# Graph layer on 32 batches: the column sum first in each pair, new orders on all engines, and an earlier flag and last correction

### Which function is being tuned?

```python
x, adj = ...                       # x: 32 x 256 x 1024, adj: 256 x 256, f32
h = jnp.maximum(_layernorm(x, axis=-1), 0.0)
x = x + _L0_gnn_ref(h, adj, L0_gnn_b1, adj, L0_gnn_b2)

def _L0_gnn_ref(x, W1, b1, W2, b2):        # K = 8, W1 = W2 = adj
    adj = _construct_adj(x, K)     # top 9 of the outer product of the mean vector, first dropped,
    xr = jnp.swapaxes(x, 1, 2)     # made symmetric, diagonal set to 1
    h = jax.nn.relu(_gc(xr, adj, W1, b1))
    h = _gc(h, adj, W2, b2)
    return jnp.swapaxes(h, 1, 2)

def _gc(x, adj, W, b):
    deg = adj.sum(axis=2, keepdims=True)
    h = x @ W.T + b
    return jnp.einsum('bij,bjh->bih', adj / deg, h)
```

### What was edited?

In each pair, the column sum becomes DVE's first operation, and the other operations of DVE, ACT and POOL are put in a new order, in the openings too. PE gets 90 and 60 small matmuls into a spare bank in its opening. The correction of the last batch is computed ahead of the last turn of the unrolled pairs (`last_tops`, `last_delta`, `last_fix`), and the flag is computed and loaded in the last turn (`find_least`, `keep_least`); SyncE loads it before it waits for the stores. `copy_sums` now waits for the count of signs of the pair before.

```diff
         def general_sync(sp):
+            general = load_least(sp)
             for i in range(XS):
                 sp.wait_ge(x_stored[i], 16 * (B // XS + (NH if i == XS - 1 else 0)))
-            with sp.If_ne(load_least(sp), 0):
+            with sp.If_ne(general, 0):
...
# ScalarE (ACT)
             def pair(s):
-                count_positive(s, 0)
                 norm_h(s, 3, 0)
                 norm_h(s, 3, 1)
                 high_h(s, 3, 0)
+                high_h(s, 3, 1)
                 relu_half(s, 0, 0)
-                high_h(s, 3, 1)
                 relu_half(s, 0, 1)
                 high_r(s, 0, 0)
                 high_r(s, 0, 1)
+                count_positive(s, 0)
+                copy_sums(s, 2)
                 relu_tops(s, 0)
-                copy_sums(s, 2)
-                norm_h(s, 4, 0)
-                norm_h(s, 4, 1)
                 relu_tops(s, 1)
-                high_h(s, 4, 0)
                 relu_half(s, 1, 0)
                 high_r(s, 1, 0)
                 relu_half(s, 1, 1)
+                norm_h(s, 4, 0)
                 high_r(s, 1, 1)
+                norm_h(s, 4, 1)
+                high_h(s, 4, 0)
                 high_h(s, 4, 1)
 
             def opening():
...
                 norm_h(one, 2, 1)
+                act.wait_ge(consts_loaded, 48)
+                nc.scalar.activation(w_hi[:], w_t[:], ACT.Copy).then_inc(w_ready, 1)
                 norm_h(one, 3, 0)
...
-                act.wait_ge(consts_loaded, 48)
-                nc.scalar.activation(w_hi[:], w_t[:], ACT.Copy).then_inc(w_ready, 1)
...
# GpSimd (POOL)
+            def last_fix(s):
+                if isinstance(s.turn, int) and s.k == B:
+                    fix_batch(s, -1)
...
             def pair(s):
+                last_fix(s)
                 low_h(s, 2, 0)
                 low_h(s, 3, 1)
                 fix_tops(s, -2)
+                keep_flag(s, 0)
+                fix_tops(s, -1)
                 power(s, 4)
-                fix_tops(s, -1)
                 gather(s, 2)
-                keep_flag(s, 0)
...
                 first_power(2)
-                first_power(3)
                 pool.wait_ge(w_ready, 1)
                 nc.gpsimd.tensor_tensor(w_lo[:], w_t[:], w_hi[:].bitcast(F32), ALU.subtract).then_inc(w_ready, 1)
                 keep_flag(two, 0)
+                first_power(3)
...
# VectorE (DVE)
                 if isinstance(s.turn, int) and s.k + off == B - 1:
-                    dve.wait_ge(q["fixed"], B)
+                    dve.wait_ge(q["last_fixed"], 1)
...
+            def last_delta(s):
+
+                if isinstance(s.turn, int) and s.k == B - 2:
+                    copy_delta(s, 2)
...
             def pair(s):
+                sum_top(s, 0)
+                out_half(s, -2, 1)
                 low_h(s, 2, 1)
-                out_half(s, -2, 1)
-                sum_top(s, 0)
+                low_h(s, 3, 0)
                 bn(s, 4, 1)
                 small_vectors(s, 0)
-                bn_end(s, 4)
-                low_h(s, 3, 0)
                 copy_delta(s, 0)
                 bn(s, 5, 0)
+                low_r(s, -1, 1)
                 bn(s, 5, 1)
-                low_r(s, -1, 1)
+                find_least(s)
+                low_r(s, 0, 0)
+                out_half(s, -1, 0)
+                top_first(s, 2)
+                bn_end(s, 4)
                 bn_end(s, 5)
-                low_r(s, 0, 0)
-                top_first(s, 2)
+                out_half(s, -1, 1)
                 variance(s, 4)
                 top_drop(s, 2)
-                out_half(s, -1, 0)
+                top_rest(s, 2)
+                top_next(s, 2)
+                keep_least(s)
                 shift(s, 4)
-                top_rest(s, 2)
-                out_half(s, -1, 1)
-                top_next(s, 2)
+                low_r(s, 0, 1)
+                top_find(s, 2)
+                top_clamp(s, 2)
                 fix(s, 0)
-                top_find(s, 2)
-                low_r(s, 0, 1)
-                top_clamp(s, 2)
+                fix(s, 1)
+                last_delta(s)
+                out_half(s, 0, 0)
                 low_r(s, 1, 0)
-                fix(s, 1)
-                out_half(s, 0, 0)
                 bn(s, 6, 0)
...
# TensorE (PE)
+            def last_tops(s):
+                if isinstance(s.turn, int) and s.k == B - 2:
+                    small_product(s, 2)
...
+            def keep_busy(count):
+                for _ in range(count):
+                    nc.tensor.matmul(ps_spare[0:ROWS, 0:2 * ROWS], pick_row[:, 0, :],
+                                     pick_row[:].rearrange("p e n -> p (e n)"), start=True, stop=True)
+
             def opening():
                 one, two = Step(-2), Step(0)
                 pe.wait_ge(consts_done, 1)
+                keep_busy(90)
                 sums(one, 2)
                 sums(one, 3)
+                keep_busy(60)
                 pe.wait_ge(consts_loaded, 48)
                 pe.wait_ge(w_ready, 2)
...
                 second_product(s, 0, 0)
+                last_tops(s)
                 second_product(s, 0, 1)
```

More of the change, by code:

```diff
@@ L172, in gnn_kernel @@
         top_steps idx_ready gathered top_summed top_ready bias_ready r8_steps r8_ready rest_ready delta_ready
-        top_relued m1_done r_made fix_steps rho_ready fix_ready fixed r_hi_ready r_lo_ready m2_half m2_done out_done last_out
+        top_relued m1_done r_made fix_steps rho_ready fix_ready fixed last_fixed r_hi_ready r_lo_ready m2_half m2_done out_done last_out
         flags_ready least_steps least_ready vec_fence pool_fence sp_fence
@@ L220, in general_pool, with general_vector @@
                                             ).then_inc(q["g_std"], 1)
-        def general_vector(dve):
-            dve.wait_ge(ident_loaded, 16)
-            with dve.If_ne(load_least(dve), 0):
+        def general_vector(dve, general):
+            with dve.If_ne(general, 0):
                 with dve.Fori(0, B) as b:
@@ L383, in copy_sums @@
                     act.wait_ge(q["fv_ready"], s.pair(off, plus=1))
+                    if s.has(off - 2, B):
+                        act.wait_ge(q["signed"], s.pair(off - 2, plus=1))
                     nc.scalar.activation(sim[0:2, 0:N], ps_fv[0:2, :], ACT.Copy).then_inc(q["fv_copied"], 1)
@@ L478, in opening @@
                 norm_h(one, 2, 1)
+                act.wait_ge(consts_loaded, 48)
+                nc.scalar.activation(w_hi[:], w_t[:], ACT.Copy).then_inc(w_ready, 1)
                 norm_h(one, 3, 0)
+                high_h(one, 3, 0)
                 norm_h(one, 3, 1)
-                high_h(one, 3, 0)
                 high_h(one, 3, 1)
                 copy_sums(one, 2)
+                norm_h(two, 2, 0)
                 count_positive(two, 0)
-                norm_h(two, 2, 0)
-                act.wait_ge(consts_loaded, 48)
-                nc.scalar.activation(w_hi[:], w_t[:], ACT.Copy).then_inc(w_ready, 1)
+                norm_h(two, 2, 1)
                 high_h(two, 2, 0)
-                norm_h(two, 2, 1)
+                high_h(two, 2, 1)
                 norm_h(two, 3, 0)
                 norm_h(two, 3, 1)
-                high_h(two, 2, 1)
                 high_h(two, 3, 0)
@@ L496, in opening @@
                 copy_sums(two, 2)
+                relu_half(two, 0, 1)
                 high_r(two, 0, 0)
-                relu_half(two, 0, 1)
                 high_r(two, 0, 1)
                 relu_half(two, 1, 0)
+                norm_h(two, 4, 0)
+                relu_half(two, 1, 1)
+                norm_h(two, 4, 1)
+                relu_tops(two, 0)
                 high_r(two, 1, 0)
[L502 to L505, removed]
                 relu_tops(two, 1)
+                high_r(two, 1, 1)
                 high_h(two, 4, 0)
                 high_h(two, 4, 1)
-                high_r(two, 1, 1)
             opening()
@@ L565, in fix_tops, with fix_batch @@
             def fix_tops(s, off):
-                if not s.has(off, B):
-                    return
+                if s.has(off, B) and not (isinstance(s.turn, int) and s.k + off == B - 1):
+                    fix_batch(s, off)
+            def fix_batch(s, off):
                 bb = s.k + off
@@ L580, in fix_tops @@
                                                    delta[:, after, :, e, t:t + 1], ALU.subtract)
-                last.then_inc(q["fixed"], 1)
+                last.then_inc(q["last_fixed" if last_batch else "fixed"], 1)
+            def last_fix(s):
+                if isinstance(s.turn, int) and s.k == B:
+                    fix_batch(s, -1)
             def keep_flag(s, off):
@@ L793, in small_vectors @@
                                         ).then_inc(q["rest_ready"], 1)
+            def last_delta(s):
+                if isinstance(s.turn, int) and s.k == B - 2:
+                    copy_delta(s, 2)
             def copy_delta(s, off):
-                if s.has(off - 2, B):
```

(89 more changed lines are left out.)

### What did one profiled run look like?

One profiled execution on the slowest core, in us unless ns is written; L12 is line 12 of the kernel. 1 busy time (PEld: TensorE's weight loads), 2 busy tenths in 40 slices (PEclk: granted clock), 3 DMA queues, 4 the chain that ended last, 5 costly groups with the idle time before them and its releaser, 6 DMA issues.

```text
span 484.0 us, 7638 instructions
## 1 busy us (share of the span) xinstructions
PE 443.6 (92%) x1928; PEld 340.7 (70%) x1928; DVE 420.8 (87%) x776; ACT 336.3 (69%) x561; POOL 198.9 (41%) x580
## 2 busy tenths in 40 slices
PE   0479799999999999999999999999999999999993
PEld 0267578687777868777777868777786877778882
DVE  6998989999999998999999899999989999867452
ACT  3678859777776968767685976778697777754430
POOL 0140454424445543434545343454545244443122
PEclk9979989999999999999999999999999999999998
DMA  8900026062442707253261716235260622122224
GB/s 303 409 10 2 1 87 241 21 261 87 177 172 87 261 0 263 83 210 137 93 253 47 251 49 248 99 124 223 86 255 6 260 88 103 73 87 88 87 88 177
DMA packets 18329, 67.72 MB, mean 140 GB/s; under 512 B 1408, under 2 KB 1792, under 8 KB 18304
## 3 DMA queue, kind: packets, MB, share of 16 engines
q1 hardware_dynamic: 18304, 67.44, 37.3%
HBM read 33.88 MB, written 33.55 MB: 139 GB/s over the span
## 4 chain that ended last, share of the span: by engine, by line
PE 71%; DVE 17%; issue 6%; ACT 2%; DMA 1%; POOL 1%; SPq 0%; DVEq 0%; POOLq 0%; ACTq 0%
PE ps_main L953 56%; PE ps_fv L1034 12%; DVE h_lo L757 6%; DVE stats L671 4%; DVE x_sb L749 4%; PE ps_top L1015 3%; DMA x_sb<-x_in 1%; ACT h_f L406 1%; DVE h_lo L834 0%; ACT r_f L439 0%; ACT h_hi L416 0%; ACT r_hi L449 0%; POOL x_sb L579 0%; DVE cols L774 0%; DVE x_sb L743 0%
## 5 line engine op out<-in xcount | busy, mean ns | idle before, releaser
L439 ACT ACTIVATE r_f<-ps_main,relu_bias 128x1024 f32<-128x1024 f32 x64 | 71.6, 1118 | 75.4 <-DVE relu_bias L784 44.5
L406 ACT ACTIVATE h_f<-x_sb,neg_mr,rstd 128x1024 f32<-128x1024 f32 x64 | 78.8, 1233 | 49.7 <-DVE neg_mr L709 41.2
L533 POOL TENSOR_TENSOR h_lo<-h_f,h_hi 128x1024 fp32r<-128x1024 f32 x28 | 68.0, 2430 | 84.7 <-ACT h_hi L416 84.3
L579 POOL TENSOR_TENSOR x_sb<-x_sb,delta 128x2 f32 x256 | 70.1, 315 | 75.4 <-DVE x_sb L749 46.8
L749 DVE SCALAR_TENSOR_TENSOR x_sb<-ps_main,bias,x_sb 128x1024 f32<-128x1024 f32 x63 | 80.7, 1280 | 22.2 <-PE ps_main L953 18.1
L765 DVE SCALAR_TENSOR_TENSOR r_lo<-r_f,r,r_hi 128x1024 fp32r<-128x1024 f32 x64 | 82.9, 1295 | 8.0 <-ACT r_hi L449 8.0
L953 PE MATMUL ps_main<-h_hi,w_lo 128*128 128x512 f32 x256 | 83.5, 408 | 6.0 <-POOL w_lo L608 5.5
L671 DVE BATCH_NORM_STATS2 stats<-x_sb 128x6 f32<-128x512 f32 x128 | 80.3, 677 | 2.5 <-DMA x_sb<-x_in 2.5
L953 PE MATMUL ps_main<-h_hi,w_hi 128*128 128x512 f32 x256 | 81.9, 402 | 0.0
L953 PE MATMUL ps_main<-r_hi,w_lo 128*128 128x512 f32 x252 | 79.2, 396 | 0.0
L953 PE MATMUL ps_main<-r_hi,w_hi 128*128 128x512 f32 x252 | 79.1, 396 | 0.0
(11 more groups left out here) (67 smaller groups left out, 462.7 us busy)
## 6 DMA issues: line engine op xcount, KB each, us to landing
out<-x_sb SPq DMA_DIRECT2D x31, 1024.0 KB, 4.0
x_sb<-x_in SPq DMA_DIRECT2D x30, 1024.0 KB, 4.8
x_sb<-x_in SPq DMA_DIRECT2D x4, 512.0 KB, 5.2
out<-x_sb SPq DMA_DIRECT2D x1, 512.0 KB, 3.3
out<-x_sb SPq DMA_DIRECT2D x2, 256.0 KB, 3.4
w_t<-w_t_in SPq DMA_DIRECT2D x1, 256.0 KB, 8.9
ident<-ident_in SPq DMA_DIRECT2D x1, 64.0 KB, 15.7
bias<-b_in SPq DMA_DIRECT2D x2, 1.0 KB, 8.6
```

What stands on the lines that cost most here:

```text
L406: nc.scalar.activation(h_f[:, bb % HS, c], x_sb[:, bb % XS, c], ACT.Relu, bias=neg_mr[:, g, e, c:c + 1], scale=rstd[:, g, e, c:c + 1], acc ...
L439: nc.scalar.activation(r_f[:, e, m], ps_main[:, m * N:(m + 1) * N], ACT.Relu, bias=relu_bias[:, g, m, e:e + 1], scale=1.0 / DEG ** 2, accu ...
L533: nc.gpsimd.tensor_tensor(h_lo[:, bb % HS, c], h_f[:, bb % HS, c], h_hi[:, bb % HS, c].bitcast(F32), ALU.subtract).then_inc(q["h_lo_pool"], 1)
L579: last = nc.gpsimd.tensor_tensor(x_sb[:, i, :, bass.ds(v, 1)], x_sb[:, i, :, bass.ds(v, 1)], delta[:, after, :, e, t:t + 1], ALU.subtract)
```

### What were the times without the change?

| | us |
|---|---|
| median of 3 runs (485.84 to 486.74) | 486.54 |
| the profiled execution | 485.78 |
| its span | 484.0 |
| PE busy | 443.6 (92%) |
| DVE busy | 420.8 (87%) |
| ACT busy | 336.3 (69%) |
| POOL busy | 198.9 (41%) |
| mean share of the 16 DMA engines, queue 1 | 37.3% |

### Faster or slower?

The edit saved 2.9% of the run time.

The changed kernel takes 472.56 us (median of 4 runs, 472.4 to 472.75) against 486.64 us for the kernel before (median of 4): the ratio is 0.9713, 95% interval 0.9696 to 0.973, or 14.1 us less. The profiled execution took 472.48 us with a span of 470.5 us.

What follows compares the result with a forecast made beforehand. The prediction took TensorE to bound the steady stage, with VectorE close behind. Gains of 6.5 (steady stage), 1 (opening) and 1.5 us (end) summed to 9 us, giving 477.5 us, range 472 to 485.5.

Steps and rivals of the forecast that it cites:

- The steady stage: 42 to 426 us, TensorE-bound: column sum first on DVE ends PE's waits for it; 6.5 us counted of about 11 us.
- the possible 11 us: Steady stage: PE's gaps total 11.5 us, 10.9 us of it waiting for the column sum, so at most about 11 us.
- The other new orders: Steady stage: norm and high parts of the next batch stand later on ACT, which feeds DVE; no separate size given.
- The opening: First product waits 5.5 us for the weights' low part; weight work moves forward, PE is kept busy; 1 us counted.
- The limit named: Opening: sums behind the first product still wait for DVE's chain of low parts, so only 1 us is counted.
- The end: End of the run: DVE's wait for POOL's correction goes and SyncE reads the flag earlier; 1.5 us counted.
- the two gains named: End: DVE's 2.36 us wait for POOL's correction goes; flag read before stores land, within 6.3 us; together 1.5 us.
- The way to end slower: DVE, blocked at pair heads by unfinished gather or late high parts, loses 0.8 us in 16 pairs: 490 us; slower 0.15.

### Why was the prediction right?

**The direction and the cause of the gain.** It was forecast that the column sum on DVE, for which PE waited 10.9 us in 14 places, would be ready in time once it stood first in DVE's pair. It was: PE has one wait of 2.3 us for it left, pairs fall from 27.85 us (mean of 12) to 27.00 us, and PE is busy 96.00 of 96 us in three windows on end. The main cause of the 14.1 us is the order of three operations at the head of DVE's pair: with only these (sum, output half, low part) in the new order the old kernel took 472.65 us against 485.68 us, 13.0 us less, and the changed kernel with them in their old order took 538.67 us. The forecast time of 477.5 us was 4.9 us too high, though, and the measured 472.56 us lies only 0.6 us above the lower end of the range.

**What the forecast did not see in that cause.** The sum was late for two reasons. It stood behind two operations, and one of them, the low part, took 2.57 us in place of 1.2 us because POOL's low part, begun 0.94 us earlier, kept it waiting. The old kernel with the sum first alone took 6.5 us less; with the output half ahead of the low part and the sum still third it took 9.5 us less, as the low part then fell behind POOL's and took 1.21 us.

**The steady stage, 6.5 us forecast, 10.5 us measured.** This is the term that was mis-sized, in two ways. First, the forecast cut the possible 11 us to 6.5 us because DVE had only 29.4 us without work over 384 us, about 2 us a pair. That was enough: in the changed kernel DVE is left with 21.9 us without work in the same windows, and after the loop's first pair PE waits for it only once more, 0.2 us in the last turn. Part of DVE's busy time was waiting besides: in the old kernel with only the three operations reordered, DVE does the same work in 405.4 us of busy time against 420.8 us, and its 28 low parts alone fell by 16.4 us (49.9 to 33.5 us). The changed kernel doesn't use this room; its DVE is busy 422.9 us. Second, the cap of about 11 us, read from the gaps of PE, was too low for what the order can give: with the three operations alone the middle of the run shrank by 12.9 us. A late sum costs PE more than its listed wait: over 12 pairs the waits for it add up to 7.1 us, and these pairs became 10.2 us shorter. Another 2.65 us lie in the loop's first pair, where the wait of 3.42 us for the sum and the half clock behind it gave way to waits of 1.17 us for the sum and 1.4 us for POOL's low part at full clock.

**The other new orders.** They were expected to cost DVE something by feeding it later. They are not needed for the gain: the three operations alone give as much within the intervals. In the traces the rest of the change gains 1.5 us each in the opening and at the end and loses 2.4 us in the middle against the three alone, 2.0 us of them in the loop's first pair, where a wait of 2.29 us is followed by about 6 us at half clock. The three operations with nothing but the early reading of the flag were not run.

**The opening, 1 us forecast, 1.3 us measured in the trace.** The limit named, that the sums behind the first product wait for DVE's low parts, holds: the first product ends 3.7 us earlier than before, but PE then waits for a low part until 34.0 us. That the number came out is partly luck, for the gain doesn't last: one pair into the loop the changed kernel is 0.5 us behind the one with the three operations alone and the old opening (85.47 against 85.00 us). What makes it stays open. Without the small matmuls, in the slowest of four executions, the first second-layer matmul came 1.8 us later, with PE at half clock after that wait, but two others took 472.39 and 472.61 us, about as long as the changed kernel.

**The end, 1.5 us forecast, 1.7 us measured in the trace.** It is the flag, one of the two gains named: with SyncE reading it behind the stores again, the stretch from the start of PE's last matmuls grew from 7.02 to 8.55 us. The earlier correction of the last batch freed DVE from its 2.36 us wait but adds little, as PE's last half product ends after it.

**The way to end slower.** It was that DVE, blocked at the head of each pair by a late gather or late high parts, loses 0.8 us a pair. This did not come about: the sum waited for the gather 1.5 us in all, in 2 pairs, and DVE's low parts waited 6.7 us in all for ACT's high parts, in 13 places, with no wait of PE behind them in the steady stage.

### What carries over to other kernels?

When the bottleneck engine waits for a tiny result, look at all that stands ahead of it in the queue of the engine that makes it, and ask of each whether it takes its usual time there; here, freeing one operation that took twice as long as its twin gave 9.5 us, and moving the sum ahead of it gave 6.5 us. Busy time of VectorE may hold waiting for GpSimd, as it did here (a mean of 1783 ns where 1195 ns sufficed), so compare the mean of a group with its shortest members before calling the engine full. Try the smallest reordering alone: three operations gave as much as new orders on four engines.

### What did the runs show of the hardware that was not expected?

Short waits of TensorE can cost about twice their length. With the three head operations put back into their old order in the changed kernel, waits of about 2.5 us were each followed by a stretch at a granted clock of 0.50; with it eight pairs lost another 1.8 us and four pairs 3.3 us, while waits of 0.5 to 0.75 us in the kernel before and one of 1.17 us, with the three operations alone, left the clock at 1.00.

VectorE's tiny operations can be blocked by GpSimd too: a `tensor_scalar` on 4 elements a partition, 170 ns in the kernel before, takes 863 ns on average in the changed kernel, where it falls into POOL's second low part in 13 of 16 pairs: one began at 278.93 us and ended at 279.86 us, 0.03 us after that part (279.83 us), and the other twelve end 0.03 us after theirs too. The three that meet no such part took 0.17 us. Lines of the changed kernel's groups on DVE:

```profile
L766 DVE TENSOR_TENSOR h_lo<-h_f,h_hi 128x1024 fp32r<-128x1024 f32 x28 | 45.2, 1617 | 6.7 <-ACT h_hi L418 6.7
...
L799 DVE TENSOR_SCALAR r<-r_raw 128x4 f32<-128x4 f32 x16 | 13.8, 863 | 0.5
```

So the changed kernel's DVE spends 11 us more in this one small operation and still holds nothing up.
